# Eight of a group's 64 B-scaled copies made by VectorE instead of ScalarE

**Trace summary.** One profiled execution on the slowest core, in us unless ns is written; L12 is line 12 of the kernel. 1 busy time (PEld: TensorE's weight loads), 2 busy tenths in 40 slices (PEclk: granted clock), 3 DMA queues, 4 the chain that ended last, 5 costly groups with the idle time before them and its releaser, 6 DMA issues.

```text
span 824.7 us, 14820 instructions
## 1 busy us (share of the span) xinstructions
PE 726.5 (88%) x4834; PEld 622.7 (76%) x4835; DVE 533.0 (65%) x875; ACT 551.6 (67%) x831; POOL 484.7 (59%) x305
## 2 busy tenths in 40 slices
PE   0999985888899989998899873799999999999994
PEld 0444444787789877987799763699999999999993
DVE  3776558998999889998999849533333333333331
ACT  1469878999999999999999710444444444444430
POOL 7636403999999999999999900123333333333322
PEclk9999985999999999999999995899999999999998
DMA  7200010111211234115423307067222222221221
GB/s 137 51 2 2 2 41 9 57 52 40 65 50 47 67 137 150 52 40 154 154 52 103 128 5 202 20 186 191 33 33 36 38 38 38 38 31 33 38 32 20
DMA packets 45677, 53.65 MB, mean 65 GB/s; under 512 B 15376, under 2 KB 33168, under 8 KB 45504
## 3 DMA queue, kind: packets, MB, share of 16 engines
q1 hardware_dynamic: 37376, 40.74, 16.3%
q0 software_dynamic: 8256, 12.33, 9.2%
HBM read 43.61 MB, written 9.44 MB: 64 GB/s over the span
## 4 chain that ended last, share of the span: by engine, by line
PE 66%; ACT 22%; DVE 7%; POOL 2%; issue 2%; DMA 1%; POOLq 0%; DVEq 0%; ACTq 0%
PE bank L1236 51%; ACT arena L696 9%; ACT arena L702 9%; PE bank L1319 7%; PE bank L1331 5%; PE bank L1495 1%; DVE arena L962 1%; POOL rows_sb L506 1%; POOL arena L522 1%; PE bank L1340 1%; DVE arena L898 1%; DMA h_res<-in_embedding,id_u 0%; ACT arena L629 0%; PE bank L1245 0%; DVE hT L962 0%
## 5 line engine op out<-in xcount | busy, mean ns | idle before, releaser
L962 DVE TENSOR_TENSOR_SCAN arena<-arena,bank 128x512 f32<-128x512 f32 x170 | 199.1, 1205 | 9.5 <-POOL g_own L506 2.5
L1319 PE MATMUL bank<-ident,arena 128*128 128x128 f32 x1024 | 161.2, 282 | 27.6 <-ACT arena L696 18.9
L696 ACT ACTIVATE arena<-arena 128x512 f32<-128x512 f32 x256 | 181.5, 711 | 5.3 <-PE bank L1319 4.5
L702 ACT ACTIVATE arena<-arena 128x508 f32<-128x508 f32 x256 | 180.2, 706 | 3.3 <-DVE arena L955 3.3
L554 POOL DMA_INDIRECT out<-rows_sb,to_u x39 | 61.9, 1587 | 174.2 <-DVE from_u L1151 87.6
L1319 PEld LDWEIGHTS bank<-ident,arena 128*128 128x128 f32 x1024 | 121.9, 145 | 50.4 <-issue 22.1
L1236 PEld LDWEIGHTS bank<-xT,arena 128*128 128x128 f32 x1248 | 147.5, 194 | 4.8 <-ACT hT L797 1.9
L1236 PE MATMUL bank<-xT,arena 128*128 128x128 f32 x1248 | 148.0, 278 | 2.2 <-ACT xT L784 2.2
L506 POOL TENSOR_TENSOR rows_sb<-hT,c_bc 128x1024 f32<-128x1024 f32 x43 | 102.0, 2373 | 42.0 <-DVE hT L962 40.1
L962 DVE TENSOR_TENSOR_SCAN hT<-arena,bank 128x512 f32<-128x512 f32 x86 | 101.2, 1203 | 7.0 <-POOL rows_sb L506 2.3
L506 POOL TENSOR_TENSOR g_own<-arena,c_bc 128x1024 f32<-128x1024 f32 x43 | 102.0, 2373 | 5.3 <-DVE arena L962 3.7
(11 more groups left out here) (195 smaller groups left out, 1028.9 us busy)
## 6 DMA issues: line engine op xcount, KB each, us to landing
c_bc<-c_rows SPq DMA_DIRECT2D x64, 256.0 KB, 3.1
arena<-in_w SPq DMA_DIRECT2D x16, 1024.0 KB, 6.7
expert_in<-hact SPq DMA_DIRECT2D x4, 512.0 KB, 4.4
out<-h_res SPq DMA_DIRECT2D x4, 512.0 KB, 5.2
arena<-in_w_in SPq DMA_DIRECT2D x1, 1024.0 KB, 5.3
h_res<-in_b SPq DMA_DIRECT2D x1, 1024.0 KB, 9.5
rows_sb<-expert_in,from_u POOLq DMA_INDIRECT x39, 2.8
out<-rows_sb,to_u POOLq DMA_INDIRECT x39, 3.8
```

Of the source, the lines that this page charges most:

```text
L696: nc.scalar.activation(wT[:, q % WSL, j, :], dtuT[:, j, :], ACT.Copy, scale=bT[:, j, q:q + 1]).then_inc(s["wT_ready"], 1)
L702: nc.scalar.activation(seqs(decay[u % ASL])[:, :, 1:L], seqs(dt_sb[:, g, d, :])[:, :, 1:L], ACT.Exp, scale=a_sb[:, d, n:n + 1]).then_inc(s ...
L962: nc.vector.tensor_tensor_scan(h_buf[u % HSL], decay[u % ASL], dbt_ps[u % DSL][:, :], 0.0, ALU.mult, ALU.add).then_inc(s["scan_ready"], 1)
L1319: ins = nc.tensor.transpose(dbt_ps[u % DSL][:, bass.ts(j, P)], wT[:, q % WSL, j, bass.ts(d, P)], ident[:, :])
```

**Timings so far.**

| | before |
|---|---|
| median of 3 runs | 827.25 us (826.67 to 829.53) |
| profiled execution, its span | 826.44 us, 824.7 us |
| busy over the span: PE, DVE, ACT, POOL | 88%, 65%, 67%, 59% |
| stretch 190 to 240 us, busy of 50: PE, DVE, ACT, POOL | 42.0, 45.7, 49.0, 47.5 us |
| stretch 340 to 390 us, the same | 46.4, 44.9, 48.8, 47.8 us |
| stretch 133 to 465 us, DVE besides the scans: gates 7.9, norms 5.8, statistics 4.6 and 1.5, copies out 4.0 | 23.8 us |
| same stretch, DVE waiting for the mix before the statistics | 5.4 us |
| same stretch, ACT: idle before the scaled copies, before the decays | 5.2, 3.3 us |
| same stretch, POOL besides the multiplies: dtu 15.3, roots 4.3 and 1.3 | 20.9 us |

**Task.**

```python
dt = jax.nn.softplus(jnp.einsum('blr,dr->bld', dt, W_dt) + b_dt)
A = -jnp.exp(A_log)
deltaA = jnp.exp(dt[..., None] * A)
deltaBu = dt[..., None] * Bm[:, :, None, :] * xconv[..., None]
...
_, h = jax.lax.associative_scan(combine, (deltaA, deltaBu), axis=1)
y = jnp.einsum('bldn,bln->bld', h, Cm) + xconv * Dskip
```

**Change tried.** For odd states, the copy of the fourth sequence of the group is made by VectorE, as a `tensor_scalar` with the same column of B, right after the scan of step tile w - 8, where ScalarE made it alongside. These are 8 of 64 copies in each group, 32 in all. ScalarE makes the other 56. The copies count on two semaphores, and their readers wait for both.

```diff
--- before.py
+++ after.py
@@ -73,6 +73,16 @@
     FIRST_LOADS, LOADS = 5, 7
     STEP_TILES = NS * ND
     U = NG * STEP_TILES
+
+    def scaled_by_dve(w):
+        return w % GT == GT - 1 and w // GT % 2 == 1
+
+    def act_scaled(w):
+        return sum(not scaled_by_dve(k) for k in range(w + 1))
+
+    def dve_scaled(w):
+        return sum(scaled_by_dve(k) for k in range(w + 1))
+
     EVAC_AT = [2, 3, 4, 5]
     YT_AT = [5, 7, 9, 11]
     GATE_AT = [7, 9, 11, 13]
@@ -277,7 +287,7 @@
             a_neg masked stats_ready rstd1_ready rstd_ready xn_ready in_turned xnT_ready x_done conv_started conv_done
             xconv_ready z_done zgate_ready projected proj_ready c_stored steps_done step_read exp_ready ln_ready
             corr_ready dt_ready dt2_ready
-            b_turned bT_ready dtu_turned dtuT_ready wT_ready dbt_ready
+            b_turned bT_ready dtu_turned dtuT_ready wT_ready wTd_ready dbt_ready
             pool_turns dve_turns act_turns dtu_ready decay_ready scan_ready g_ready
             g_used y_even_out y_odd_out yT_ready skip_set yg_ready mix_ready h2_ready var3_ready rstd3_ready
             x2_ready x2_stored h2_stored x2_turned x2T_ready logits_ready logits_read shifted
@@ -683,10 +693,14 @@
             def dtuT_copy(g, j, source):
                 act.wait_ge(s["dtu_turned"], g * GT + j + 1)
                 if g > 0:
-                    act.wait_ge(s["wT_ready"], GT * (NS * g - 1) + j + 1)
+                    w = GT * (NS * g - 1) + j
+                    act.wait_ge(s["wT_ready"], act_scaled(w))
+                    act.wait_ge(s["wTd_ready"], dve_scaled(w))
                 nc.scalar.activation(dtuT[:, j, :], source, ACT.Copy).then_inc(s["dtuT_ready"], 1)
 
             def with_b(w):
+                if scaled_by_dve(w):
+                    return
                 q, j = w // GT, w % GT
                 g = q // NS
                 if j == 0 and q >= WSL:
@@ -753,7 +767,8 @@
                         dtuT_copy(g + 1, DTC_AT.index(v), o_ps[:, :])
             def last_x2T_copy(half):
                 act.wait_ge(s["x2_turned"], 2 * (NG - 1) + half + 1)
-                act.wait_ge(s["wT_ready"], GT * NG * NS)
+                act.wait_ge(s["wT_ready"], act_scaled(U - 1))
+                act.wait_ge(s["wTd_ready"], dve_scaled(U - 1))
                 nc.scalar.activation(dtuT[:, half, :], last_x2_ps[half][:, :],
                                      ACT.Copy).then_inc(s["x2T_ready"], 1)
 
@@ -954,6 +969,19 @@
             for k in range(ASL):
                 nc.vector.memset(seqs(decay[k])[:, :, 0:1], 0.0).then_inc(s["columns_clear"], 1)
 
+            def with_b(w):
+                q, j = w // GT, w % GT
+                if q >= WSL:
+                    dve.wait_ge(s["dbt_ready"], ND * (q - WSL + 1))
+                dve.wait_ge(s["dtuT_ready"], (q // NS) * GT + GT)
+                dve.wait_ge(s["bT_ready"], q // NS + 1)
+                nc.vector.tensor_scalar(wT[:, q % WSL, j, :], dtuT[:, j, :], bT[:, j, q:q + 1], None,
+                                        ALU.mult).then_inc(s["wTd_ready"], 1)
+
+            for w in range(W_LEAD):
+                if scaled_by_dve(w):
+                    with_b(w)
+
             def scan_of(u):
                 dve.wait_ge(s["decay_ready"], u + 1)
                 dve.wait_ge(s["dbt_ready"], u + 1)
@@ -991,6 +1019,9 @@
             for g in range(NG):
                 for v in range(STEP_TILES):
                     scan_of(g * STEP_TILES + v)
+                    w = g * STEP_TILES + v + W_LEAD
+                    if w < U and scaled_by_dve(w):
+                        with_b(w)
                     if g > 0 and v in EVAC_AT[1::2]:
                         y_out(g - 1, EVAC_AT.index(v))
                     if g > 0 and v in GATE_AT:
@@ -1312,7 +1343,8 @@
 
             def turn_back(u):
                 q, d = u // ND, u % ND
-                pe.wait_ge(s["wT_ready"], GT * q + GT)
+                pe.wait_ge(s["wT_ready"], act_scaled(GT * q + GT - 1))
+                pe.wait_ge(s["wTd_ready"], dve_scaled(GT * q + GT - 1))
                 if u >= DSL:
                     pe.wait_ge(s["scan_ready"], u - DSL + 1)
                 for j in range(GT):
```

**Predicted.** The prediction saw a near tie of three engines in the scan stage, paced by ScalarE; VectorE's 332 us replacing ScalarE's 327 would, with friction, lengthen the stage by about 3 us, to 830.5 us for the kernel, range 823 to 842.

**Effect.** The kernel now needs 0.93% more time.

| | before | after |
|---|---|---|
| median | 827.07 us (826.67 to 829.53) | 834.21 us (833.98 to 835.44) |
| ratio | | 1.0093 (95%: 1.0077 to 1.0108) |
| span of the profiled execution | 824.7 us | 832.2 us |
| first scan starts, last scan ends | 133.87, 471.35 us | 133.80, 478.85 us |

The change costs 7.1 us. The two profiled spans differ by 7.5 us, and the stretch from the first to the last scan by 345.05 - 337.48 = 7.6 us: the whole loss lies in the scan stage.

The account below looks back on a forecast made before the run.

Parts of the forecast that it names:

- the price of a copy: On VectorE in the scan stage: each 128x512 tensor_scalar costs about 0.60 us, 19 us for all 32.
- ScalarE paces the whole scan stage before the change: Scan stage: ScalarE starts an activation every 0.61 us, 327 us of work; the change takes 19.5 us off it.
- The strongest rival: Scan stage: with ScalarE out of the way most of VectorE's idle time closes, kernel 821 us; faster was given 0.22.
- a worse case: VectorE's copies in the scan stage: a running GpSimd multiply keeps each out about 1 us, kernel 850 us; chance 15%.
- The pacemaker moves to VectorE: Scan stage: VectorE, with 332 us of work, replaces ScalarE, which had 327; group 0 stays paced by GpSimd.
- GpSimd's share: GpSimd in the scan stage: stays at 128 multiplies of 2.37 us, 304 us, plus 21 us, 325 in all.

**Why the prediction was wrong in size.**

The main cause of the measured outcome: VectorE becomes the engine that paces the scan stage, because each of its 32 copies occupies it for 1.0 us, of which only 0.38 us is work and the rest waiting for a GpSimd multiply that is running. Copies cut to 64 of 512 columns that still waited for GpSimd took the kernel to 833.59 us; copies of the same width and place read from PSUM, which do not wait, took 824.85, and with the copies left out it took 823.51, against 834.21 after the change and 827.07 before.

These records of the profile before bear on the price of a copy, VectorE's first, then GpSimd's:

```profile
40.45 0.19 DVE L930 TENSOR_SCALAR arena<-arena 128x64 f32<-128x64 f32 x1
...
59.71 1.23 DVE L896 TENSOR_SCALAR arena<-arena 128x2048 f32<-128x2048 f32 x1 [1.18 <-ACT arena L629]
...
64.77 1.21 DVE L940 TENSOR_SCALAR arena<-arena 128x64 f32<-128x64 f32 x1 [1.51 <-ACT arena L663]
```

```profile
64.67 3.71 POOL L475 TENSOR_TENSOR arena<-arena 128x512 f32<-128x512 f32 x3 [1.35 <-ACT arena L636]
```

- **ScalarE paces the whole scan stage before the change.** This held in the first group of sequences only. In the middle of that group ScalarE was busy for all of 39.14 us; with its share of the 32 activations gone and nothing on VectorE in their place it took 36.69, at the same granted clock of 1.00. The second group took 86.04 us before and 85.95 without them. No engine was busy there for more than 84.50 us (ScalarE), and what sets its pace before the change is open. The whole kernel gained 3.4 us, to 823.5, from 19.5 us of relief. As the forecast counted no gain from this relief, this step did not move its sum. The strongest rival that the forecast named, 821 us because ScalarE is out of the way, was not reached even without any copy on VectorE.
- **The price of a copy: 0.60 us, 19 us in all. This is the step that failed.** It measured 1.0 us, 31.5 us in all. The 0.60 was drawn as a line through two different instructions, one with one column of scalars at 128 columns (0.20 us from start to start) and one with two at 256, read as 0.34 us: four in 1.37 us, of which the last takes 0.41, are 0.32 us apart. The copy's own time is only 0.38 us. The two errors have opposite signs, and the one left out, 19 us of waiting behind the multiplies, is larger by far than the 7 us counted too high.
- **The waiting was named as a worse case, at 15% and 850 us.** The mechanism was right, both numbers were not. The record that gave it away stood in the profile before, as did the price of a copy that need not wait. The tensor_scalar of 128x64 at 64.77 took 1.21 us while GpSimd's first of three additions ran, and ended with it; the one of the same shape at 40.45 took 0.19. That deserved the chance of the main case, as the copies would meet a GpSimd that was busy for 94% of the stage. And a line from the 0.28 us record of 128x128 to the 1.23 us of 128x2048 gives 0.47 us for 128x512, where 0.46 was measured. The cost of the worse case was put too high, because the waiting was 0.6 us for each copy, not 1, and because not every microsecond on VectorE reaches the end: VectorE's idle time in the stage shrank from 21.2 to 5.5 us.
- **The pacemaker moves to VectorE.** This held: in the second group VectorE is busy for 87.32 of 88.76 us after the change. It held in the middle of the first group too, which the forecast had left to GpSimd: there VectorE is busy for all of 40.43 us and GpSimd for 39.43. Over the stage, the scans at 1.11 us (284 us), 24 us of other work and the copies' measured 31.5 us give 339.7 us, and the profile has VectorE busy for 339.6 us of 345.05. A match this close is partly chance, as the same sum without copies gives 308 us for the kernel before, where VectorE was busy for 316.3. With the forecast's 19 us for the copies the sum would be 327. A run whose copies had just about that price (128x512 read from PSUM, 0.64 us each, no waiting) took 831.9 us, close to the 830.5 forecast. So with the forecast's price the time would have come out near the forecast; what lies above it comes with the waiting.
- **GpSimd's share.** The forecast left it at 2.37 us for each multiply. A multiply that had to wait for a copy mostly took 2.54 to 2.58 us, and GpSimd's busy time in the stage rose by 5.1 us. This is the smaller part. With copies of 64 columns from SBUF the multiplies stayed at a mean of 2.38 us, and the kernel took 833.59 us all the same, only 0.6 us less than after the change, which is within the spread of these runs (828.93 to 835.38).

TensorE's granted clock over the stage was 0.96 after and 0.98 before, and 0.99 both without copies on VectorE and with narrow ones read from PSUM. It does not explain the loss: with VectorE's copies taking every second element first it was 0.99, and the stage took 345.09 us, as long as at 0.96. TensorE waited more for the scans in the slower kernel (22.0 us before its turns back in after, 7.9 before).

**What to carry to other kernels.**

Before moving work to VectorE beside a busy GpSimd, ask what kind of copy it becomes. Here a float32 tensor_scalar from SBUF to SBUF waited for the multiply that GpSimd was running, at 64 columns as at 512, and behind the wide ones GpSimd waited too. Price an instruction from its own form, with the busiest neighbour it will have, and take one record that is far too long for its shape as a finding, not as noise. When three engines stand within 4% of each other, relief of the first may be worth little, here 3.4 of 19.5 us. Look at each part of a stage by itself: what paces the first group need not pace the others.

**What the runs showed of the hardware.**

- A float32 tensor_scalar of 128x512 from SBUF to SBUF takes 0.38 us from start to start when no GpSimd multiply is running, and up to 2.1 us when one is; from PSUM it takes 0.64 us, with records of 720 to 752 ns beside a busy GpSimd.
- Taking every second element first changes neither: 459, 972 and 2211 ns as least, median and largest, against 454, 966 and 2209 ns.
- A copy that waits usually goes as soon as the running multiply ends, ahead of a multiply that is ready too. Once, among the 32 narrow ones, it was passed over, and a copy of 64 columns lasted 3.83 us.
